# State loop of a selective scan: every fourth product with the B row on GpSimd, and the last-column copies on ScalarE

### Which function is being tuned?

```python
x = x + state_space(layernorm(x), ...)         # the stage of this change
x = x + top1_mixture(layernorm(x), ...)
x = x + attention(layernorm(x), ...)
x = x + top2_mixture(layernorm(x), ...)

# state_space, 256 channels e, 16 states n, 1024 positions
def step(h, inp):
    dt, b_t, c_t, x_t = inp
    A_bar = jnp.exp(dt[:, :, None] * A)
    h = A_bar * h + (dt * x_t)[:, :, None] * b_t[:, None, :]
    y = jnp.einsum('ben,bn->be', h, c_t)
    return (h, y)
```

### What was edited?

In the steps `g` with `g % 4 == 3` (eight of 32) ScalarE copies the B row from PSUM to the new tile `b_rows`, and GpSimd multiplies `dtx` with it into `dbx`, in its own order ahead of the C products of step `g - 1`. VectorE leaves that product out. The scans wait for the semaphore of whichever engine made the product, and TensorE's next B row for ScalarE's copy. The last columns of the states of the first chunk are copied to `carry` by ScalarE ahead of the next step's exponentials, and the C product on GpSimd waits for that.

```diff
--- before.py
+++ after.py
@@ -154,6 +154,7 @@
     dbx = sb("dbx", [P, 2, HALVES, CH])
     h = sb("h", [P, BUFS, HALVES, CH])
     c_rows = sb("c_rows", [P, BUFS, CH])
+    b_rows = sb("b_rows", [P, CH])
     carry = sb("carry", [P, N_STATE, HALVES])
     unused = sb("unused", [P, 2])
     yg = gate
@@ -173,6 +174,7 @@
     s_z, s_low, s_exp, s_ln, s_dt, s_dtx = (sem(n) for n in ("z", "clamped", "exp", "ln", "dt", "dtx"))
     s_a = sem("exp_a")
     s_brow, s_crow, s_crow_sb = sem("b_row"), sem("c_row"), sem("c_row_sb")
+    s_brow_sb, s_dbx_pool, s_carry = sem("b_row_sb"), sem("dbx_on_gpsimd"), sem("carry")
     s_abar, s_dbx, s_h, s_hc, s_red = sem("abar"), sem("dbx"), sem("h"), sem("hc"), sem("reduced")
     s_direct, s_yg, s_y, s_added = sem("direct"), sem("yg"), sem("y"), sem("added")
 
@@ -184,6 +186,23 @@
 
     def cols(n):
         return slice(n * CH, (n + 1) * CH)
+
+
+
+    def on_pool(g):
+
+        return g % 4 == 3
+
+    def pool_products(g):
+
+        return sum(on_pool(i) for i in range(g))
+
+    def wait_for_dbx(eng, g):
+
+        if on_pool(g):
+            eng.wait_ge(s_dbx_pool, pool_products(g) + 1)
+        else:
+            eng.wait_ge(s_dbx, g - pool_products(g) + 1)
 
     ctx.enter_context(nc.allow_non_contiguous_dma(reason="small per-channel vectors"))
     block = ctx.enter_context(nc.Block())
@@ -235,12 +254,18 @@
                 for tile, value, done in initial:
                     n_cols = tile.shape[1] // PIECES
                     nc.gpsimd.memset(tile[:, at * n_cols:(at + 1) * n_cols], value).then_inc(done, 1)
+            if g + 1 < STEPS and on_pool(g + 1):
+                pool.wait_ge(s_brow_sb, pool_products(g + 1) + 1)
+                pool.wait_ge(s_dtx, (g + 1) // N_STATE + 1)
+                pool.wait_ge(s_h, g * HALVES)
+                nc.gpsimd.tensor_tensor(dbx[:, (g + 1) % 2, :, :], dtx[:, (g + 1) // N_STATE, :, :],
+                                        b_rows[:, :].unsqueeze(1).broadcast_to([P, HALVES, CH]), ALU.mult).then_inc(s_dbx_pool, 1)
             pool.wait_ge(s_crow_sb, g + 1)
             for e in range(HALVES):
                 v = h[:, g % BUFS, e, :]
+                if n == 0:
+                    pool.wait_ge(s_carry, g * HALVES + e + 1)
                 pool.wait_ge(s_h, g * HALVES + e + 1)
-                if n == 0:
-                    step(nc.gpsimd.tensor_copy(carry[:, it, e:e + 1], v[:, CH - 1:CH]))
                 nc.gpsimd.tensor_tensor(v, v, c_rows[:, g % BUFS, :], ALU.mult).then_inc(s_hc, 1)
 
     @block.scalar
@@ -287,8 +312,18 @@
             for e in range(HALVES):
                 if g:
                     act.wait_ge(s_h, (g - 1) * HALVES + e + 1)
+                if 0 < g <= N_STATE:
+                    nc.scalar.activation(carry[:, g - 1, e:e + 1], h[:, (g - 1) % BUFS, e, CH - 1:CH], ACT.Copy).then_inc(s_carry, 1)
                 act.wait_ge(s_dt, n * HALVES + HALVES)
                 nc.scalar.activation(abar_bank[e], dt[:, n, e, :], ACT.Exp, scale=neg_a[:, e, it:it + 1]).then_inc(s_abar, 1)
+
+        def copy_b(g):
+
+            if on_pool(g):
+                act.wait_ge(s_brow, g + 1)
+                if pool_products(g):
+                    act.wait_ge(s_dbx_pool, pool_products(g))
+                nc.scalar.activation(b_rows[:, :], b_bank, ACT.Copy).then_inc(s_brow_sb, 1)
 
         def copy_c(g):
             act.wait_ge(s_crow, g + 1)
@@ -305,6 +340,7 @@
         decay(0)
         for g in range(STEPS):
             if g + 1 < STEPS:
+                copy_b(g + 1)
                 copy_c(g + 1)
                 decay(g + 1)
             if g in (2, 4):
@@ -389,6 +425,8 @@
         def scaled_input(g):
 
             n = g // N_STATE
+            if on_pool(g):
+                return
             dve.wait_ge(s_brow, g + 1)
             dve.wait_ge(s_dtx, n + 1)
             if g >= 2:
@@ -402,10 +440,10 @@
                 if g >= BUFS:
                     dve.wait_ge(s_red, (g - BUFS) * HALVES + e + 1)
                 dve.wait_ge(s_abar, g * HALVES + e + 1)
-                dve.wait_ge(s_dbx, g + 1)
+                wait_for_dbx(dve, g)
                 if n:
 
-                    dve.wait_ge(s_hc, (g - N_STATE) * HALVES + e + 1)
+                    dve.wait_ge(s_carry, (g - N_STATE) * HALVES + e + 1)
                 start = carry[:, it, e:e + 1] if n else 0.0
                 nc.vector.tensor_tensor_scan(h[:, g % BUFS, e, :], abar_bank[e], dbx[:, g % 2, e, :], start, ALU.mult, ALU.add).then_inc(s_h, 1)
 
@@ -510,8 +548,10 @@
 
         def b_row(g):
 
-            if g:
-                pe.wait_ge(s_dbx, g)
+            if g and on_pool(g - 1):
+                pe.wait_ge(s_brow_sb, pool_products(g))
+            elif g:
+                wait_for_dbx(pe, g - 1)
             pe.wait_ge(s_bc_parts, g // N_STATE + 1)
             row(g, 0, b_bank).then_inc(s_brow, 1)
```

### Where does the old version spend its time?

How to read it: one execution, slowest core, us unless ns; L and a number is a source line. 1 busy time by engine, 2 the same in 40 slices (tenths; PEclk the granted TensorE clock), 3 DMA queues, 4 the chain that set the end, 5 groups by cost and what they waited for, 6 DMA issues and landing times. The chain is left out here.

```text
span 473.6 us, 7900 instructions; the slowest of 8 cores (464.3 to 473.6 us)
## 1 busy us (share of the span) xinstructions
PE 368.7 (78%) x1809; PEld 184.9 (39%) x1830; DVE 292.5 (62%) x543; ACT 227.6 (48%) x434; POOL 168.1 (35%) x232
## 2 busy tenths in 40 slices
PE   2987997876977784999454970499999999896597
PEld 1523432322522322578222420144444443274466
DVE  4148896999699965146675670188879885002124
ACT  4253567354344522653350250186876877731161
POOL 3203675578699650013390220141024411231000
PEclk9986887687788885999786795599999999979669
DMA  4510000000000000000012514630000000000000
GB/s 94 119 1 1 2 0 1 0 2 1 0 0 1 1 0 0 1 1 3 12 51 87 182 57 119 177 99 1 3 1 1 3 1 1 2 1 0 1 1 12
DMA packets 17234, 12.34 MB, mean 26 GB/s; under 512 B 6817, under 2 KB 14137, under 8 KB 17192
## 3 DMA queue, kind: packets, MB, share of 16 engines
q1 hardware_dynamic: 16320, 11.03, 8.9%
q10 hardware_dynamic: 872, 0.80, 0.6%
HBM read 7.90 MB, written 3.41 MB: 24 GB/s over the span
## 5 line engine op out<-in xcount | busy, mean ns | idle before, releaser
L1345 DVE TENSOR_REDUCE att_top<-ps 128x1 f32<-128x512 f32 (+3 forms) x152 | 91.7, 657 | 42.3 <-PE ps L1454 27.6
L1287 ACT ACTIVATE att_pT<-ps 128x512 f32<-128x512 f32 (+3 forms) x192 | 81.2, 496 | 53.9 <-PE ps L1498 52.0
L244 POOL TENSOR_TENSOR ssm_h<-ssm_h,ssm_c_rows 128x512 f32<-128x512 f32 x64 | 80.5, 1271 | 16.4 <-DVE ssm_h L410 11.6
L1454 PE MATMUL ps<-k_stack,q_stack 128*128 128x512 bf16 (+3 forms) x183 | 54.1, 339 | 29.6 <-DMA k_stack<-stack_rows 28.0
L528 PE MATMUL ps<-ssm_h,ident 128*128 128x512 f32 x128 | 76.2, 727 | 1.1 <-POOL ssm_h L244 1.1
L291 ACT ACTIVATE ps<-ssm_dt,ssm_neg_a 128x512 f32<-128x512 f32 x64 | 44.0, 691 | 58.3 <-DVE ssm_h L410 57.7
L1230 POOL TENSOR_SCALAR_AFFINE_SELECT att_pT<-att_pT 128x512 f32<-128x512 f32 x32 | 20.3, 635 | 115.6 <-ACT att_pT L1287 96.5
L1498 PE MATMUL ps<-q_stack,k_stack 128*128 128x512 bf16 (+3 forms) x185 | 52.3, 331 | 4.4 <-ACT att_pT L1287 3.2
L396 DVE TENSOR_TENSOR ssm_dbx<-ssm_dtx,ps 128x1024 f32<-128x1024 f32 x32 | 39.1, 1220 | 13.8 <-PE ps L509 10.5
L1512 PE MATMUL ps<-att_pT,att_v_group 128*32 128x512 f32 (+3 forms) x384 | 42.0, 509 | 2.2 <-POOL att_pT L1230 0.7
L528 PEld LDWEIGHTS ps<-ssm_h,ident 128*128 128x128 f32 x128 | 28.8, 232 | 30.9 <-issue 28.9
(11 more groups left out here) (254 smaller groups left out, 478.3 us busy)
## 6 DMA issues: line engine op xcount, KB each, us to landing
stack_rows<-parts_then_experts SPq DMA_DIRECT2D x12, 192.0 KB
q_stack<-stack_rows SPq DMA_DIRECT2D x6, 200.0 KB
k_stack<-stack_rows SPq DMA_DIRECT2D x6, 200.0 KB
parts_then_experts<-in_L_ffn_W SPq DMA_DIRECT2D x2, 512.0 KB
parts_then_experts<-in_L_ffn_w SPq DMA_DIRECT2D x1, 1024.0 KB
x_sb<-in_L_attn_resid SPq DMA_DIRECT2D x2, 256.0 KB, 3.9
att_v_next<-att_xl SPq DMA_DIRECT2D x1, 508.0 KB
stack_rows<-parts_then_experts SPq DMA_DIRECT2D x12, 32.0 KB
```

What stands on the lines that cost most here:

```text
L244: nc.gpsimd.tensor_tensor(v, v, c_rows[:, g % BUFS, :], ALU.mult).then_inc(s_hc, 1)
L1287: nc.scalar.activation(pT[:, q % PV_BUFS, j, lo:CH], t_bank[k % T_BANKS][:, lo:CH], ACT.Exp, scale=SCALE).then_inc(s_p, 1)
L1345: nc.vector.tensor_reduce(top[:, u % 2, j:j + heads, qt % HALF, k0 // CH], scores, AX.X, ALU.max).then_inc(s_max, 1)
L1454: t = nc.tensor.matmul(out[:, h, :], qst[:, g, j, qt * P:(qt + 1) * P], kst[:, g, j // 2, k0:k0 + n], start=True, stop=not diagonal)
```

### How fast was the old version?

| | |
|---|---|
| time, median of 2 runs | 473.26 us (471.23 to 475.3) |
| the profiled execution | time 475.11 us, span 473.6 us on core 2, the slowest of 8 |
| spans of the cores | 464.3 to 473.6 us |
| granted TensorE clock, die 0 and die 1 | 0.864 and 0.899 |
| busy over the span | PE 368.7, DVE 292.5, ACT 227.6, POOL 168.1 us |
| first and last scan of the state loop start | 40.7 and 170.9 us |

### What happened to the run time?

New time over old: 1.012, so slower.

The changed kernel took 481.48 us in the median of 20 runs (476.34 to 491.75), the kernel before, on the same chips, 475.26 us in the median of 19. The ratio is 1.012 (95% interval 1.0083 to 1.0157), which on 475.26 us is 5.7 us (3.9 to 7.5): slower, by over twice what was forecast, and with a median 1 us above the upper end of the range. The executions fall in two groups, in which every core was granted 0.87 or more of TensorE's clock or some cores had about 0.83: 471.1 us before and 477.1 after in the first, 475.3 and 482.2 in the second, 6.0 and 6.9 us apart.

What follows compares the result with a forecast made beforehand. The prediction took VectorE as the state loop's limit, at 3.75 us a step. Its terms, -1 + 0.6 + 1.6 + 0.3 + 1 = +2.5 us on 473.3, gave 475.8 us, range 470.5 to 480.5.

Steps and rivals of the forecast that it cites:

- step 7: State loop, a product moved to GpSimd: the only one forecast to gain, 1 us.
- the loop's end: End of the state loop: GpSimd ends about a step behind, costing 1 us.
- step 11, Step 19: State loop: its product lies ahead of a B row that TensorE brings late anyway, gain about 0.
- The products of 1.22 us on VectorE and 2.35 us on GpSimd: State loop: durations taken for a B-row product on VectorE and one of dtx's size on GpSimd.
- Step 3: State loop: lies where TensorE's convolutions set the pace, gain about 0.
- Step 15: State loop: its product queues behind dtx on GpSimd, 0.6 us lost.
- Step 23: State loop: its product queues behind two memsets on GpSimd and comes about 1.6 us late.
- Steps 27 and 31: Late state loop: GpSimd's backlog costs them what they would have gained, some 0.3 us more.
- What follows is only moved: All behind the state loop: moved by the loop's +2.5 us and otherwise unchanged.
- The forecast's way to a faster kernel: VectorE's waits for TensorE absorb the backlog behind the memsets; five products gain 1 us each, giving 468.5 us.

### Why the direction was right and the size wrong

The forecast was +2.5 us, of a gain at step 7 and losses at steps 15, 23, 27, 31 and the loop's end. Measured were 5.7 us by the ratio. The main cause of the slowdown is that a product costs GpSimd 2.35 us at places where that engine is in the way. Around step 11 its instructions block VectorE's copies in SBUF (into `bc_parts`, from which TensorE spreads the rows of B and C), on which TensorE waits: 2.8 us, of which 2.0 us went when that one product was held back until the copies were done. From step 23 on the products stand in GpSimd's queue behind memsets and C products while scans, and at the end TensorE, wait for them: 3.2 to 3.8 us on cores of like clock, which went when the last three products were back on VectorE.

- **The products of 1.22 us on VectorE and 2.35 us on GpSimd**: right, both measured so. VectorE's busy time fell by 7 us.
- **Step 3 gains nothing and step 7 gains 1 us**: wrong in the place, nearly right in the sum. At the higher clock step 3 gained 0.5 us and step 7 only 0.2, as its scan waited for GpSimd's product, which had waited for ScalarE's copy of the B row. Together they gained 0.7 us, and 0 to 0.4 on the cores of the lower clock. That the sum came near 1 us is luck.
- **Step 11 gains about nothing, as TensorE brings the B row late anyway**: this is the step that failed. From scan 9 to 12 the loop took 2.8 us more (15.06 against 17.86 us). The forecast priced the product in its queue, and not what it does to VectorE. VectorE's cast of 64x512 took 1.92 us in place of 0.60, and its 32x512 copy 1.20 in place of 0.28, each until GpSimd had ended its instruction; the other 0.5 us came behind them, where six of eight cores ran TensorE at a granted clock of 0.50. With GpSimd's product held back until these copies were done, and nothing else changed, the cast took 0.42 us, no core had 0.50 there, and scans 9 to 12 took 15.90 us: 2.0 of the 2.8 us were this product. The other 0.8 us belong to the carry copies, the small copies of the states' last columns: with them alone on ScalarE, GpSimd's C products ran without a pause and the copy took 1.20 us. The forecast had said only that ScalarE has room for them.
- **Step 15 loses 0.6 us behind dtx**: right, 0.8 us.
- **Step 19 gains nothing**: right. On cores of like clock 17 to 19 is the same.
- **Step 23 comes 1.6 us late behind the memsets**: right, 1.6 us on cores of like clock. With the memsets moved out of the loop the same stretch, 19 to 23, took 14.55 us, less than the 15.33 of before: a product on GpSimd with no memset in front of it does gain 0.8 us.
- **Steps 27 and 31 lose another 0.3 us**: 0.5 us, but all at step 31 and not by the backlog. It stayed with the memsets gone, as no product of VectorE stands behind the last scan to fill the wait.
- **1 us at the end of the loop**: undersized, 0.7 us to GpSimd's last C product and another 1.0 us (0.3 to 0.5 at the lower clock) to the next stage. TensorE had waited 2.62 us in place of 1.36, and its last eight adds took 5.73 us in place of 4.77, at a granted clock of 0.70 in place of 1.00. With the products of steps 23, 27 and 31 back on VectorE all of it went.
- **What follows is only moved**: the traces show no clear change behind the start of the next stage.

With what was measured at the higher clock, the sum is -0.7 + 2.8 + 0.8 + 1.6 + 0.5 + 0.7 + 1.0 = 6.7 us, inside the interval of the ratio (3.9 to 7.5). The forecast's own terms made 2.9 of it, 2.8 came from the one it had at zero, and 1.0 from TensorE's slower adds. The forecast's way to a faster kernel, a backlog absorbed by VectorE's waits for TensorE, did not happen: those waits all lie ahead of step 20, and the backlog begins behind it.

The Trainium skill, page "SBUF — State Buffer", section "SBUF: two separate sides", says that VectorE and GpSimd share one pair of ports, as "an exclusive lock, not a bandwidth split": whichever starts first holds it for its whole instruction, where VectorE's is in a two-port mode, or has two inputs from SBUF while GpSimd's reads SBUF. The traces agree: the blocked forms were the SBUF-to-SBUF copy and cast, and once, at 1.90 us, the subtraction of two SBUF tiles, while subtractions, scans and products with one input from PSUM kept their times beside GpSimd.

### What carries over to other kernels?

Before work goes to GpSimd, list what VectorE does in the same stretch by where its operands lie: what reads only PSUM plus one SBUF tile runs beside it, but an SBUF-to-SBUF copy or an operation on two SBUF tiles can wait for the rest of GpSimd's instruction, and a long instruction makes that wait long. Price an offloaded instruction by what stands ahead of it in the other engine's queue, step by step, and expect the least from the last one, with nothing behind it to fill the wait. Look, too, at the granted clock of what TensorE does behind a longer wait: at the end of this loop it was 0.70 in place of 1.00. Work pushed out of a loop to relieve an engine must still end before the block does.

### What did the runs show of the hardware?

- A VectorE copy of 32x512 bfloat16 in SBUF took 0.28 us when it started in a gap of GpSimd and 1.20 us when a GpSimd instruction was running, a cast of 64x512 0.42 us alone and 1.92 us, a subtraction of two SBUF tiles 0.69 alone and 1.90 us. Each ended 0.14 to 0.55 us after GpSimd's instruction.
- It goes the other way too: in the kernel before, GpSimd's C product that started 0.05 us after VectorE's copy took 1.35 us in place of 1.27, on all eight cores; of the other C products none took over 1.29.
- A small GpSimd instruction (the 0.18 us carry copy) between two long ones left the gap in which VectorE's copy ran. Taking it away cost 0.9 us on the copy.
- TensorE's last eight adds of the loop took 4.77 us at a granted clock of 1.00 after a wait of 1.36 us, and 5.73 us at 0.70 after a wait of 2.62 us.
